# Ternary feed-forward: x rows on ScalarE instead of GpSimd, half a batch earlier, and a reordered prologue

### What is the reference?

```python
def _act_quant(x):
    scale = 127.0 / jnp.clip(jnp.max(jnp.abs(x), axis=-1, keepdims=True), 1e-05)
    return jnp.clip(jnp.round(x * scale), -128.0, 127.0) / scale
def _weight_quant(w):
    scale = 1.0 / jnp.clip(jnp.mean(jnp.abs(w)), 1e-05)
    return jnp.clip(jnp.round(w * scale), -1.0, 1.0) / scale
def _bitlinear(x, w):
    return jnp.einsum('bsi,oi->bso', _act_quant(x), _weight_quant(w))
y = _layernorm(x)                       # eps 1e-5, 256 wide
gate = jax.nn.silu(_bitlinear(y, w_gate))      # 1024 wide
x = x + _bitlinear(gate * _bitlinear(y, w_up), w_down)
```

### Which lines change?

Normalising and scaling move to ScalarE, as x * rstd - mean * rstd; GpSimd keeps the small operations on one value a row, now four. `root` and `normalise` of batch b + 2 run in batch b; the maximum of b + 1 is in step 0, statistics of b + 2 in step 2, the clip of b + 1 in step 3. In the prologue the absolute sum of w_down goes to ScalarE, its quantising to VectorE, and batch 1 is normalised ahead of the first tile.

```diff
+    def ends(k, i):
+
+        return isinstance(k, int) and k == batches // 2 - 1
...
-            def normalise(b, i):
+            def root(b):
                 pool.wait_ge(stats_done, b + 1)
+                wait(pool, xn_done, b)
                 nc.gpsimd.tensor_tensor(mv[:, :, 1:2], mv[:, :, 1:2], consts[:, :, 1:2], ALU.add).then_inc(rstd_done, 1)
-                pool.wait_ge(rstd_done, b * 2 + 1)
+                pool.wait_ge(rstd_done, b * 4 + 1)
                 nc.gpsimd.tensor_tensor(rstd[:, :, 0:1], mv[:, :, 1:2], consts[:, :, 0:1], ALU.pow).then_inc(rstd_done, 1)
-                pool.wait_ge(rstd_done, b * 2 + 2)
-                wait(pool, xscaled, b)
-                alone(pool)
-                for t in range(QT):
-                    ins = nc.gpsimd.tensor_scalar(xn[:, t, :], x_in[i][:, t, :], mv[:, t, 0:1], rstd[:, t, :],
-                                                  ALU.subtract, ALU.mult)
-                ins.then_inc(xn_done, 1)
-
-            def scale(b):
-                pool.wait_ge(xs_done, b + 1)
-                wait(pool, xT_full, b)
-                alone(pool)
-                for t in range(QT):
-                    ins = nc.gpsimd.tensor_scalar(xr[:, t, :], xn[:, t, :], xs[:, t:t + 1], ROUND, ALU.mult, ALU.add)
-                ins.then_inc(xscaled, 1)
-
-            normalise(0, 0)
-            scale(0)
-            pool.wait_ge(down_scale, 1)
-            nc.gpsimd.tensor_scalar(raw[2][:, :], raw[2][:, :], wscale[:, 2:3], 1.0, ALU.mult, ALU.min).then_inc(down_chain, 1)
-            pool.wait_ge(down_chain, 1)
-            nc.gpsimd.tensor_scalar(raw[2][:, :], raw[2][:, :], -1.0, ROUND, ALU.max, ALU.add).then_inc(down_chain, 1)
+                pool.wait_ge(rstd_done, b * 4 + 2)
+                nc.gpsimd.tensor_tensor(negative[:, :, 0:1], mv[:, :, 0:1], rstd[:, :, 0:1], ALU.mult).then_inc(rstd_done, 1)
+                pool.wait_ge(rstd_done, b * 4 + 3)
+                nc.gpsimd.tensor_tensor(negative[:, :, 1:2], negative[:, :, 0:1], consts[:, :, 2:3], ALU.mult
+                                        ).then_inc(rstd_done, 1)
+
+            for b in range(2):
+                root(b)
 
             def body(k, i, first, last):
-                if not last:
-                    normalise(k * 2 + (i + 1), 1 - i)
-                    scale(k * 2 + (i + 1))
+                if not ends(k, i):
+                    root(k * 2 + (i + 2))
...
-                        pe.wait_ge(down_chain, 2)
+                        pe.wait_ge(wq_done, 3)
...
+            def normalise(b, i):
+                act.wait_ge(rstd_done, b * 4 + 4)
+                wait(act, xscaled, b)
+                for t in range(QT):
+                    ins = nc.scalar.activation(xn[:, t, :], x_in[i][:, t, :], ACT.Identity, bias=negative[:, t, 1:2],
+                                               scale=rstd[:, t, :])
+                ins.then_inc(xn_done, 1)
+
+            def scale_x(b):
+                act.wait_ge(xs_done, b + 1)
+                wait(act, xT_full, b)
+                for t in range(QT):
+                    ins = nc.scalar.activation(xr[:, t, :], xn[:, t, :], ACT.Copy, bias=ROUND, scale=xs[:, t:t + 1])
+                ins.then_inc(xscaled, 1)
+
             act.wait_ge(w_loaded[1], 16)
             nc.scalar.activation(wabs[:, :], raw[1][:, :], ACT.Abs, accum_out=wsum[:, 1:2]).then_inc(wsum_done, 1)
+            act.wait_ge(w_loaded[2], 16)
+            act.wait_ge(wsum_done, 2)
+            nc.scalar.activation(wabs[:, :], raw[2][:, :], ACT.Abs, accum_out=wsum[:, 2:3]).then_inc(wsum_done, 1)
+            normalise(0, 0)
             store_weight(0, 0, gate, 1)
+            scale_x(0)
             store_weight(1, 0, hT, 3)
             store_x(0, 0, up)
+            normalise(1, 1)
...
+                    if n == 1 and not last:
+                        scale_x(b + 1)
+                    if n == 3 and not ends(k, i):
+                        normalise(b + 2, i)
...
+                wait(dve, xscaled, b)
...
-            dve.wait_ge(w_loaded[2], 16)
-            dve.wait_ge(wsum_done, 2)
-            nc.vector.tensor_reduce(wsum[:, 2:3], raw[2][:, :], AX_X, ALU.add, apply_absolute_value=True).then_inc(wsum_done, 1)
             weight_scale(slice(0, 2), down[0][:, 0:2], 1, wscale_done)
-            weight_scale(slice(2, 3), down[1][:, 0:1], 2, down_scale)
             dve.wait_ge(wscale_done, 1)
+            quantise(0)
             x_scales(0, 0)
-            quantise(0)
             quantise(1)
             store_weight(0, 1, up, 2)
+            weight_scale(slice(2, 3), down[1][:, 0:1], 2, down_scale)
             store_weight(1, 1, gate, 4)
             clip_x(0, 0)
+            statistics(1, 1, 1)
+            dve.wait_ge(down_scale, 1)
+            quantise(2)
 
             def body(k, i, first, last):
                 b = k * 2 + i
@@ -1476,13 +1493,12 @@
                     if not first or n >= 2:
                         back = n < 2
                         add_back(tile - 2, 1 - i if back else i, (n - 2) % QT, k - (back and i == 0))
-                    if not last:
-                        if n == 0:
-                            statistics(b + 1, 1 - i, k + (i + 1))
-                        if n == 1:
-                            x_scales(b + 1, 1 - i)
-                        if n == 2:
-                            clip_x(b + 1, 1 - i)
+                    if n == 0 and not last:
+                        x_scales(b + 1, 1 - i)
+                    if n == 2 and not ends(k, i):
+                        statistics(b + 2, i, k + 2)
+                    if n == 3 and not last:
+                        clip_x(b + 1, 1 - i)
             all_batches(dve, body)
             end = batches * QT
             clip_h(end - 1, 1)
```

More of the change, by code:

```diff
@@ L1117, in ternary_ffn @@
         xqT = [sb(f"xqT{i}", [P, QT, D], BF16) for i in range(2)]
-        stats, mv, rstd, consts = sb("stats", [P, QT, 6]), sb("mv", [P, QT, 2]), sb("rstd", [P, QT, 1]), sb("consts", [P, QT, 2])
+        stats, mv, rstd, consts = sb("stats", [P, QT, 6]), sb("mv", [P, QT, 2]), sb("rstd", [P, QT, 1]), sb("consts", [P, QT, 3])
+        negative = sb("negative", [P, QT, 2])
         xmax, xstep, xs = sb("xmax", [P, QT]), sb("xstep", [P, QT]), sb("xs", [P, QT])
@@ L1134, in ternary_ffn @@
         const_done, wsum_done, wtotal_done, wchain = sem("const_done"), sem("wsum_done"), sem("wtotal_done"), sem("wchain")
-        wscale_done, wq_done, wT_full, wT_act, wT_dve = sem("wscale_done"), sem("wq_done"), sem("wT_full"), sem("wT_act"), sem("wT_dve")
-        down_scale, down_chain = sem("down_scale"), sem("down_chain")
+        wscale_done, wq_chain, wq_done, wT_full, wT_act, wT_dve = sem("wscale_done"), sem("wq_chain"), sem("wq_done"), sem("wT_full"), sem("wT_act"), sem("wT_dve")
+        down_scale = sem("down_scale")
         chain, stats_done, rstd_done, xn_done = sem("chain"), sem("stats_done"), sem("rstd_done"), sem("xn_done")
@@ L1193, in _ @@
             nc.gpsimd.memset(ones[:, :], 1.0).then_inc(const_done, 1)
-            for n, value in enumerate((-0.5, 1e-5)):
+            for n, value in enumerate((-0.5, 1e-5, -1.0)):
                 nc.gpsimd.memset(consts[:, :, n:n + 1], value).then_inc(const_done, 1)
-            pool.wait_ge(const_done, 3)
+            pool.wait_ge(const_done, 4)
             nc.gpsimd.memset(ident[:, :], 0.0).then_inc(const_done, 1)
-            pool.wait_ge(const_done, 4)
+            pool.wait_ge(const_done, 5)
@@ L1276, in down_product @@
                 mm.then_inc(down_full, 1)
-            pe.wait_ge(const_done, 5)
+            pe.wait_ge(const_done, 6)
             pe.wait_ge(wsum_done, 2)
@@ L1442, in quantise @@
                 w = raw[i][:, :]
-                nc.vector.tensor_scalar(w, w, wscale[:, i:i + 1], 1.0, ALU.mult, ALU.min).then_inc(wchain, 1)
-                dve.wait_ge(wchain, 3 + i)
+                nc.vector.tensor_scalar(w, w, wscale[:, i:i + 1], 1.0, ALU.mult, ALU.min).then_inc(wq_chain, 1)
+                dve.wait_ge(wq_chain, 1 + i)
                 nc.vector.tensor_scalar(w, w, -1.0, ROUND, ALU.max, ALU.add).then_inc(wq_done, 1)
```

### What does the profiler show before the change?

One profiled execution on the slowest core, in us unless ns is written; L12 is line 12 of the kernel. 1 busy time (PEld: TensorE's weight loads), 2 busy tenths in 40 slices (PEclk: granted clock), 3 DMA queues, 4 the chain that ended last, 5 costly groups with the idle time before them and its releaser, 6 DMA issues. The chain is left out here.

```text
span 3732.9 us, 59401 instructions
## 1 busy us (share of the span) xinstructions
PE 3355.6 (90%) x21364; PEld 2240.0 (60%) x21364; DVE 1910.5 (51%) x2695; ACT 1565.6 (42%) x2426; POOL 1976.4 (53%) x1453
## 2 busy tenths in 40 slices
PE   5999999999999999999999999964657999999788
PEld 4665666665666566565666666633435666666577
DVE  3344344345344443534443443426766888888553
ACT  1333334333333333333433433322327878888321
POOL 2666586576667567658656766664213332222232
PEclk9999999999999999999999999986888999999899
DMA  2010010010001101001001000002111111110111
GB/s 83 18 45 26 19 46 28 24 44 26 26 21 37 31 15 53 26 20 43 26 26 47 26 25 15 16 1 90 51 57 45 59 50 45 51 56 29 53 35 34
DMA packets 173531, 137.03 MB, mean 37 GB/s; under 512 B 7264, under 2 KB 163296, under 8 KB 173280
## 3 DMA queue, kind: packets, MB, share of 16 engines
q1 hardware_dynamic: 173280, 133.69, 11.5%
HBM read 116.89 MB, written 16.78 MB: 36 GB/s over the span
## 5 line engine op out<-in xcount | busy, mean ns | idle before, releaser
L350 POOL TENSOR_TENSOR a_total<-a_total,a_p 128x1024 f32<-128x1024 f32 x384 | 915.0, 2383 | 406.9 <-ACT a_p L776 396.1
L934 DVE TENSOR_REDUCE a_most<-a_mx 128x2 f32<-128x1024 f32 x512 | 626.1, 1223 | 970.5 <-PE a_mx L566 970.4
L776 ACT ACTIVATE a_p<-a_st 128x1024 f32<-128x1024 f32 x512 | 497.4, 1023 | 408.0 <-PE a_st L592 407.1
L605 PE MATMUL a_pv<-a_p,a_v 128*64 128x512 f32 x2048 | 495.7, 605 | 0.9 <-ACT a_p L776 0.9
L1936 DVE CUSTOM_DVE_ANT_0 c_masked<-c_slot,c_penalty 128x1024 f32<-128x1024 f32 x256 | 312.7, 1222 | 33.0 <-PE c_slot L1775 28.4
L350 POOL TENSOR_TENSOR a_total<-a_p 128x1024 f32<-128x1024 f32 x64 | 152.7, 2385 | 312.4 <-ACT a_p L776 312.4
L1854 ACT ACTIVATE c_probs<-c_masked,c_shift 128x1024 f32<-128x1024 f32 x256 | 295.0, 1153 | 46.4 <-DVE c_shift L1936 45.0
L497 PE MATMUL a_turn<-a_wvh,a_cTh 128*128 128x256 f32 x1024 | 303.2, 296 | 1.6 <-DVE a_kT1l L905 1.0
L1785 PE MATMUL c_tb<-c_ident,c_probs 128*128 128x128 f32 x2048 | 284.1, 281 | 7.3 <-DVE c_pt L1943 6.6
L1785 PEld LDWEIGHTS c_tb<-c_ident,c_probs 128*128 128x128 f32 x2048 | 222.2, 142 | 113.9 <-issue 52.8
L498 PE MATMUL a_turn<-a_wvl,a_cTh 128*128 128x256 f32 x1024 | 289.8, 283 | 0.0
(11 more groups left out here) (274 smaller groups left out, 6556.5 us busy)
## 6 DMA issues: line engine op xcount, KB each, us to landing
a_wk_raw<-in_L_xattn_Wkv SPq DMA_DIRECT2D x64, 256.0 KB, 2.8
a_wv_raw<-in_L_xattn_Wkv SPq DMA_DIRECT2D x32, 512.0 KB, 4.2
a_ctx_in<-in_ctx SPq DMA_DIRECT2D x30, 512.0 KB, 4.8
a_wq_raw<-in_L_xattn_Wq SPq DMA_DIRECT2D x64, 128.0 KB, 2.7
c_k_in<-in_ctx SPq DMA_DIRECT2D x16, 512.0 KB, 4.4
c_v<-in_ctx SPq DMA_DIRECT2D x16, 512.0 KB, 4.0
a_xn<-in_x SPq DMA_DIRECT2D x8, 512.0 KB, 4.6
a_xo<-in_x SPq DMA_DIRECT2D x8, 512.0 KB, 4.0
```

The lines of the kernel that those rows point to most:

```text
L350: nc.gpsimd.tensor_tensor(total[par][:, :, :], before, p[:, k % RING, :, :], ALU.add).then_inc(sum_done, 1)
L605: mm = nc.tensor.matmul(pv[e * DH:(e + 1) * DH, :], v[(j // 2) % 2][:, k, col:col + DH], p[:, k % RING, e, :], start=False, stop=(k == BLO ...
L776: nc.scalar.activation(p[:, k % RING, :, :], st[k % 2][:, :, :], ACT.Exp, scale=SCALE).then_inc(exp_done, 1)
L934: nc.vector.tensor_reduce(most[:, i // QT, i % QT, :], mx[:, :, :], AX_X, ALU.max).then_inc(mx_free, 1)
```

### How fast was the old version?

| | before |
|---|---|
| median of three runs | 3732.06 us |
| the profiled execution's own time | 3734.7 us |
| its span | 3732.9 us |
| mean granted TensorE clock | 0.967 |
| busy, whole span: PE / DVE / ACT / POOL | 90% / 51% / 42% / 53% |
| ternary stage, 2615 to 2645 us: PE / DVE / ACT / POOL busy | 19.07 / 23.38 / 10.40 / 8.27 of 30 us |
| granted clock there | 0.89 |
| granted clock, 2645 to 2675 us | 0.83 |

### What happened to the run time?

About level: a run takes 0.49% less time than it did.

The changed kernel takes 3711.19 us (median of five runs, 3709.21 to 3714.04) against 3729.13 us for the kernel before on the same chip; the ratio is 0.9951, with a 95% interval of 0.9936 to 0.9966. The profiled execution spans 3712.2 us, with a mean granted clock of 0.971. Outside the ternary stage nothing was edited, and the stage starts at nearly the same place (2522.40 us before, 2523.09 after).

A forecast was written before the change was run, and what follows sets the result against it. It took the steady ternary stage to be bound by serial preparation of the next batch, with nothing saturated. About 3 us for each of 7 batches (21) plus 7 in the prologue gave 28, so 3704 us, 8 in 10 between 3692 and 3716.

The forecast's parts named there:

- 21 from the steady batches: Ternary stage, steady part: a net gain of about 3 us for each of 7 batches, 21 us in all.
- 7 from the prologue: Prologue: moving w_down's two passes from GpSimd to VectorE brings tile 1 about 7 us sooner.
- starting the chain sooner removes both waits: Steady batch: VectorE's waits at the maximum (1.94 us) and the clip (3.90 to 4.59), 5.8 to 6.5 together, should go.
- ScalarE has room for eight more passes: Steady batch: eight 128x256 passes of about 0.4 us, some 3 us beside ScalarE's 10 busy of 30.
- The clip at the end of step 3: Turn of a batch: the next gate product waits for it; gate 1.0 and silu 1.1 cost VectorE 2.2 us, or 3.
- The net of a batch: Steady batch: waits removed less gate and silu added, about 3 us gained in each of 7 batches.
- The batch of 29.07 us stood for all: Steady part before the change: one batch, 2665.56 to 2694.63, taken as 29.07 us, of which VectorE works about 22.3.
- Tile 1 comes about 7 us sooner: Prologue: w_down's two GpSimd passes hold back tile 1; on VectorE they take about 2.7 us; tile 0 hardly moves.
- a low clock throughout: Whole stage, counter-case: TensorE alone needs 30.8 us a batch, 1.8 more than now; the kernel ends at about 3738.
- table loads around Identity: ScalarE, counter-case: two loads of 1.28 us a batch take back up to 20 us and leave about 3724.

### Why the prediction had the direction right and the gain came to two thirds of its size

The prediction was 3704 us, between 3692 and 3716, a gain of 28: 21 from the steady batches and 7 from the prologue. The measured 3711.19 lies in that range. The gain is 17.9 us, and the stage in its trace is 19.0 shorter: 14.0 and 5.0.

The main cause of the measured gain of 17.9 us (3729.13 to 3711.19) is in VectorE's waits. Before, it waited about 1.9 us a batch for GpSimd's normalised rows and about 4 us for a clip held up by the late turning of x. After, both are gone, and a new wait of 3.9 us ahead of the first tile of each batch but the first takes their place: before that tile TensorE has to wait for the clip of the batch's rows, which the change put at the end of the batch before. A batch fell from 28.32 to 26.23 us, which makes 14.0 us from tile 1 to tile 31; the prologue brought 5.0 more.

- **The stage is a serial chain and no engine is full, so starting the chain sooner removes both waits.** The waits did go: VectorE waited 46.0 us in these two places before and 5.2 after. But the first of them, for the normalised rows, goes with ScalarE's passes alone, without the earlier start. VectorE worked 21.5 us of the batch of 29.07, not 22.3.
- **ScalarE has room for eight more passes, about 0.4 us each.** Right in effect, low in size. Four passes back to back took 2.08 and 1.70 us. The Trainium skill, "ScalarE: Activation LUTs", "What ACT_TABLE_LOAD costs", gives 186 ns + 0.833 ns an element, 93 ns more for each operand of one value a row, and 93 ns of overlap. An estimate from this is 586 ns for the normalising and 492 for the scaling at 256 elements. The trace agrees, with 589 and 498 in the median.
- **The clip at the end of step 3 puts gate and silu into VectorE's path, 2.2 us, or 3 at half clock.** This is the step that failed, as a mis-sized term. The wait measured 3.9 us, and the up product ended it. TensorE sits idle 5.6 us ahead of it, comes back with a granted clock of 0.50 (1.2 GHz), and does gate and up in 1.7 us each, one after the other; up ends later than the silu, and the prediction left it out. From the clip's end to the silu's end alone it is 3.3 us (gate 1.9, silu 1.1, 0.3 for the two handovers), up ends 0.4 later, and 0.2 more pass until VectorE starts; the forecast of 3 had neither the handovers nor up. With TensorE kept busy by 40 unused matmuls the clock there was 1.00, the wait was 2.6 us, ended by the silu, and a batch took 24.84 us: 1.3 us of the wait go with the clock, 2.6 with the order. With the clip alone moved back to step 2 the wait was 0.3 us, the clock stayed at 1.00, a batch took 22.74 us, and the kernel took 0.9882 of the time before instead of 0.9951. The net of a batch was 2.1 us, not 3: about 5.9 us of old waits less the new 3.9.
- **The batch of 29.07 us stood for all.** It was one of the long ones; the mean was 28.32. The two waits that were to go, put at 5.8 to 6.5 us, were 5.9 in the mean of the later batches (1.94 and 3.92).
- **Tile 1 comes about 7 us sooner, since w_down's passes go from GpSimd to VectorE, and tile 0 hardly moves.** Half right. With these two passes alone moved in the kernel before, tile 1 came 8.0 us sooner, 1.6 of it at tile 0 already. In the changed kernel it came only 5.0 sooner, and tile 0 1.9 later: normalising batch 1 stands in ScalarE's queue ahead of tile 0's silu and ahead of the copies of w_down, and waits 5.6 us for GpSimd's root. The root can begin only behind VectorE's statistics of batch 1, and its power operation took 2.32 us there, where the kernel before needed 1.03. With that normalising alone moved behind, tile 1 came 2.9 us sooner. With all of batch 1's work out of the prologue it came 8.4 sooner.
- **Against it, a low clock throughout.** It did not come. The granted clock was 0.83 to 0.91 in the stretches of one batch, about as before; within a batch it was 0.50 around the idle time and for the first matmuls behind it and 1.00 in the rest. The price put on it, 30.8 us a batch, was high too: at 0.50 one group of matmuls started 1.7 us after the other, and four groups a tile with the turning of x make about 29.0, an estimate from these rows.
- **Against it, table loads around Identity.** There were none: the stage has one load of 1.28 us. The Trainium skill, "ScalarE: Activation LUTs", "Table sets: the hidden batching unit", says that identity, copy and abs are in every set, and the trace agrees.

Of the two halves of the change as it was made, the new engine earned the steady part. With ScalarE's passes and the chain begun where it was before, tile 1 to tile 31 took 189.9 us, against 189.0 with the earlier start and 203.0 before. The earlier start was worth 0.9 us there as it was made and cost 8.4 in the prologue; with the clip in step 2 it is worth 25.5 (189.91 - 164.43). In that kernel the granted clock was 1.00; with ScalarE's passes alone it fell to 0.50 at 5.5 us of idle TensorE at the turn of a batch, as in the kernel before at 7.9. How much of the old wait of 3.9 us was the clock was not run, nor was the earlier start with GpSimd's passes kept, so what it would give alone is open.

### What carries over to other kernels?

When a chain is begun sooner, follow it to its last link: here every link moved forward but the clip, which moved back by a step, and that put a wait of 3.9 us into each batch but the first; with the clip moved back a batch was 3.5 us shorter. Where a waiting engine has two things to wait for, write down both ends at the clock that TensorE will have after its idle time; the one that was short in the old trace may not be the one that ends last. And in an in-order queue ask what stands behind an early job that itself waits.

### What did the runs show of the hardware?

Two of VectorE's operations, the clip of x and the rounding of h, took longer while GpSimd ran a long pass, and ended just after it. The timeline of the kernel before, in the prologue:
```profile
2548.98 7.17 POOL L1226 TENSOR_SCALAR b_raw<-b_raw,b_wscale 128x2048 f32<-128x2048 f32 x1
...
2554.38 2.05 DVE L1400 TENSOR_SCALAR b_xqT<-b_xqT 128x1024 bf16<-128x1024 bf16 x1 [0.70 <-ACT b_xqT L1334]
...
2561.74 2.19 DVE L1419 TENSOR_SCALAR b_hs<-b_h,b_hscale 128x1024 f32<-128x1024 f32 x1
```
The clip started 1.77 us before GpSimd's pass ended (2548.98 + 7.17 = 2556.15) and ended 0.28 us after it. It took 2.05 us, and 0.43 in the kernel with w_down quantised on VectorE; the rounding of h took 2.19 us, against 0.75 later in the same kernel, and ended 0.55 us after GpSimd's second pass (2556.24 + 7.14 = 2563.38). Not every operation was held: in between the product of gate and up, with one input in PSUM, took its usual 1.28 us and the maximum of h its usual 1.22. The Trainium skill, "SBUF — State Buffer", "SBUF: two separate sides", calls the port pair that the two engines share an exclusive lock, held for the whole instruction, on which the loser fully blocks. The clip's end agrees with it. It went the other way too: in the changed kernel GpSimd's power operation on 128x4 took 2.32 us and ended at 2556.16, 0.03 us after VectorE's second pass over w_down (2554.90 + 1.23), where the kernel before, with no such pass beside it, took 1.03.

The same two passes took 7.17 and 7.14 us on GpSimd and 1.29 and 1.23 on VectorE. And more work on TensorE made the stage shorter: 40 matmuls (4.53 us) in each of seven batches, whose results nothing reads, took 9.2 us off it. The one thing they change is the granted clock of the matmuls behind them, 1.00 in place of 0.50.
